# DMA transposes partly moved to TensorE, and output weights loaded in paced pieces

**Profiler page.** How to read it: one execution, slowest core, us unless ns; L and a number is a source line. 1 busy time by engine, 2 the same in 40 slices (tenths; PEclk the granted TensorE clock), 3 DMA queues, 4 the chain that set the end, 5 groups by cost and what they waited for, 6 DMA issues and landing times.

```text
span 2126.6 us, 22668 instructions; the slowest of 8 cores (2099.6 to 2126.6 us)
## 1 busy us (share of the span) xinstructions
PE 1980.2 (93%) x9090; PEld 892.2 (42%) x9090; DVE 802.3 (38%) x854; ACT 729.2 (34%) x640; POOL 105.7 (5%) x180
## 2 busy tenths in 40 slices
PE   0188999999999999999999999999999799999999
PEld 0033444444444444444444444444444344444444
DVE  3665662444551000024333333344441111426664
ACT  3475654333322111134444444444441000102331
POOL 2000010000000000000000000000000000000000
PEclk9999999999999999999999999999999899999999
DMA  9589996433346854121313131322227865646763
GB/s 315 169 204 214 203 193 161 84 70 71 72 78 119 159 119 90 59 55 45 64 41 70 35 70 35 70 40 65 51 44 135 233 196 152 190 155 188 208 189 111
DMA packets 152360, 256.38 MB, mean 121 GB/s; under 512 B 105664, under 2 KB 105792, under 8 KB 136896
## 3 DMA queue, kind: packets, MB, share of 16 engines
q0 software_dynamic: 25344, 165.69, 33.3%
q1 hardware_dynamic: 126912, 89.25, 16.7%
HBM read 218.21 MB, written 85.98 MB: 143 GB/s over the span
## 4 chain that ended last, share of the span: by engine, by line
PE 85%; DMA 10%; DVE 3%; ACT 1%; issue 1%; SPq 0%; POOL 0%; DVEq 0%; ACTq 0%; POOLq 0%
PE pp L478 32%; PE pp L460 25%; PE pp L405 17%; PE pp L488 11%; DMA xqT<-xq 4%; DMA s_x<-xs 1%; DMA xs<-s_x 1%; DMA s_x<-x 1%; DMA wf<-WfT 1%; DVE wf L791 1%; DMA znT<-zn 0%; DMA x<-xN 0%; DVE bst L694 0%; DVE x L728 0%; SPq L261 0%
## 5 line engine op out<-in xcount | busy, mean ns | idle before, releaser
L478 PE MATMUL pp<-u,wgt 128*128 128x512 bf16 x3200 | 690.8, 379 | 0.0
L460 PE MATMUL pp<-znT,wp 128*128 128x512 bf16 x2560 | 553.0, 379 | 4.0 <-DMA wp<-WP 3.4
L478 PEld LDWEIGHTS pp<-u,wgt 128*128 128x128 bf16 x3200 | 313.1, 98 | 377.6
L460 PEld LDWEIGHTS pp<-znT,wp 128*128 128x128 bf16 x2560 | 250.4, 98 | 306.5 <-issue 4.9
L405 PE MATMUL pp<-wq,xqT 128*128 128x512 bf16 x1024 | 233.8, 392 | 28.9 <-DMA xqT<-xq 21.8
L405 PE MATMUL pp<-wr,xqqT 128*128 128x512 bf16 x1024 | 221.3, 379 | 0.6 <-DVE z L737 0.6
L837 DVE TENSOR_SCALAR ge<-ge 128x1024 f32<-128x1024 f32 x40 | 27.8, 695 | 403.5 <-ACT ge L658 403.5
L405 PEld LDWEIGHTS pp<-wq,xqT 128*128 128x128 bf16 x1024 | 102.1, 100 | 160.2 <-issue 48.7
L488 PE MATMUL pp<-wo,gatB 128*128 128x512 bf16 x640 | 143.3, 387 | 15.5 <-DVE xs L853 15.5
L405 PEld LDWEIGHTS pp<-wr,xqqT 128*128 128x128 bf16 x1024 | 100.0, 98 | 121.8 <-issue 1.4
L839 DVE SCALAR_TENSOR_TENSOR ti<-ti,u 128x1024 f32<-128x1024 f32 x40 | 49.0, 1226 | 268.6 <-ACT ti L663 268.6
(11 more groups left out here) (85 smaller groups left out, 1215.8 us busy)
## 6 DMA issues: line engine op xcount, KB each, us to landing
wgt<-WG POOLq DMA_DIRECT2D x20, 1280.0 KB, 9.0
wp<-WP POOLq DMA_DIRECT2D x40, 512.0 KB, 5.6
x<-xN POOLq DMA_DIRECT2D x16, 1024.0 KB, 9.1
wf<-WfT POOLq DMA_DIRECT2D x16, 1024.0 KB, 34.8
s_x<-x POOLq DMA_DIRECT2D x16, 1024.0 KB, 9.8
s_x<-vbo POOLq DMA_DIRECT2D x16, 1024.0 KB, 10.2
xs<-s_x SPq DMA_DIRECT2D x64, 256.0 KB, 4.0
s_x<-xs SPq DMA_DIRECT2D x64, 256.0 KB, 3.8
```

Source lines behind the costliest of these rows:

```text
L460: mm = pe.matmul(M.pp[n % 4][:, q * 512:(q + 1) * 512], M.wp[b % 4][:, i * 128:(i + 1) * 128], M.znT[:, o:o + 512], start=(i == 0), stop=( ...
L478: mm = pe.matmul(M.pp[m % 4][:, q * 512:(q + 1) * 512], M.wgt[b % 2][:, k:k + 128], M.u[c][:, o:o + 512], start=(c == 0), stop=(c == KH - 1))
```

**Timings so far.**

| What | Value |
|---|---|
| Time, median of 3 runs | 2127.09 us |
| Profiled execution: time, span of its slowest core | 2128.16 us, 2126.6 us |
| Busy: TensorE matmul (PE), its weight loads (PEld) | 1980.2 us (93%), 892.2 us (42%) |
| Busy: VectorE (DVE), ScalarE (ACT), GpSimd (POOL) | 802.3, 729.2, 105.7 us |
| Chain that ended last: TensorE, DMA | 85%, 10% of the span |
| TensorE idle ahead of L443 (waits for the weight sums) | 93.9 us |
| One weight load of the first FFN (L405 PEld), mean | 100 ns |
| One weight load of the projections and of the gates | 98 ns |
| ScalarE, one PSUM buffer of 1,024 columns (L649) | 1114 ns |

**Task.**

```python
x = x + 0.5 * ffn(layernorm(x), W)     # first FFN
x = x + attn(layernorm(x), Wl, ...)    # recurrent block
x = x + 0.5 * ffn(layernorm(x), W)     # second FFN, same W

def ffn(x, W):
    alpha = max(mean(abs(W)), 1e-8)
    w_q = clip(round(W / alpha), -1, 1)
    beta = max(max(abs(x), axis=-1) / 127, 1e-8)
    x_q = clip(round(x / beta), -127, 127)
    return einsum('bsi,oi->bso', x_q, w_q) * alpha * beta

def attn(x, ...):                      # hidden width 2560
    left = gelu(x @ Wl + bl)
    conv = causal_conv4(x @ Wr + br)   # one filter per channel
    r, i = sigmoid(conv @ Wa + ba), sigmoid(conv @ Wi + bi)
    log_a = -8 * softplus(-lam) * r
    h[t] = exp(log_a[t]) * h[t-1] + sqrt(1 - exp(2 * log_a[t])) * i[t] * conv[t]
    return (left * h) @ Wo + bo
```

**Modification.** The three first rounded tiles and all sixteen normalised tiles are now turned by TensorE into PSUM, and copied from there by VectorE (`xq_out`) and ScalarE (`zn_out`); rounded tiles 3 to 15 and those of the second FFN are still turned by a DMA. In the first FFN three PSUM buffers rotate for the products from its fifth half-tile on, and the fourth takes the turned tiles. The projection weights 1 to 3 are asked for earlier. The blocks 1 to 3 of `Wo` come in twelve pieces, each asked for after a certain evacuation of the output product. Left out below are the new semaphores, the identity matrix that GpSimd makes, and the renaming of PSUM buffers (`M.pr`) in later stages.

```diff
@@ -51,6 +51,19 @@
 
 
 PROJ = [(0, 0), (1, 0), (0, 1), (1, 1)] + [(b, p) for b in range(2, 40) for p in range(2)]
+
+
+def ffn_bank(f, j, h):
+
+
+    n = 2 * j + h
+    return n if f == 0 and n < 4 else (n - 4) % 3 if f == 0 else n % 4
+
+
+def ffn_free(f, j, h):
+
+    n = 2 * j + h
+    return n - 2 if f == 0 and n >= 7 else 32 * f + n - 3
 
 
 def proj_done(b):
...
@@ -128,6 +142,10 @@
     M.misc = at("misc", 16, F32, 206.5625)
 
     M.pp = [E_(nc.psum_tensor("pp%d" % i, [128, 1024], F32)) for i in range(4)]
+
+
+    M.pr = [M.pp[i] for i in (1, 2, 0, 3)]
+    M.ptr = [p.bitcast(BF16) for p in M.pp]
 
     def sem(name):
         return E_(nc.semaphore(name))
...
@@ -222,6 +244,11 @@
     return (n, 0) if n < 16 else ((n - 16) // 3, 1 + (n - 16) % 3)
 
 
+def turned(f, j):
+
+    return 16 * (13 * f + j + 1 - 3 * (1 - f))
+
+
 def wait_wq(eng, S, c):
 
     if c in MADE:
@@ -255,22 +282,13 @@
         out = M.xqT[f][j % 3][:].rearrange("p (c t) -> p c t", t=128)
         sp.dma_start(out=out, in_=M.xq[f][:], transpose=True).then_inc(S.xq_turned, 16)
 
-    def turn_zn(j):
-        sp.wait_ge(S.zn_done, j + 1)
-        out = M.znT[:].rearrange("p (c t) -> p c t", t=T)[:, :, rows(j)]
-        sp.dma_start(out=out, in_=M.zn[:], transpose=True).then_inc(S.zn_turned, 16)
-
     sp.dma_start(out=M.vecs[:, 0:NVEC], in_=M.vec).then_inc(S.vec_in, 16)
-    for j in range(3):
-        turn_xq(0, j)
     for c in range(KD):
         wait_wq(sp, S, c)
         sp.dma_start(out=M.s_wq[rows(c), :], in_=M.wq[0][c][:]).then_inc(S.wq_st, 16)
     turn_xq(0, 3)
-    for j in range(NTL):
-        if 2 <= j < NTL - 2:
-            turn_xq(0, j + 2)
-        turn_zn(j)
+    for j in range(4, NTL):
+        turn_xq(0, j)
 
     for b in range(KH):
         sp.wait_ge(S.pr_ev, 40 + 2 * b + 2)
...
@@ -350,9 +373,12 @@
         store_x(po, M, S, 0, j)
         if j + NX < NTL:
             load_x(po, M, S, 0, j + NX)
-    po.wait_ge(S.xq_turned, 16 * NTL)
-    for b in (1, 2, 3):
-        load_wp(b)
+        if j == 13:
+            po.wait_ge(S.xq_done, NTL)
+            load_wp(1)
+            load_wp(2)
+        if j == 14:
+            load_wp(3)
     for b in range(4, 40):
         po.wait_ge(S.pr_mm, proj_done(b - 4))
         load_wp(b)
@@ -373,10 +399,13 @@
     def load_wr(c):
         po.dma_start(out=M.wq[1][c][:], in_=M.s_wq[rows(c), :]).then_inc(S.wr_in[c], 16)
 
-    po.dma_start(out=M.wo[1][:], in_=M.WO[1]).then_inc(S.wo_in[1], 16)
-    po.wait_ge(S.g_out, 2 * KH)
-    for k in (2, 3):
-        po.dma_start(out=M.wo[k][:], in_=M.WO[k]).then_inc(S.wo_in[k], 16)
+    for i in range(4):
+        po.wait_ge(S.xs_in[i], 16)
+    for k in (1, 2, 3):
+        for i in range(4):
+            po.wait_ge(S.wo_ev, 4 * (k - 1) + i)
+            o = slice(i * 2560, (i + 1) * 2560)
+            po.dma_start(out=M.wo[k][:, o], in_=M.WO[k][:, o]).then_inc(S.wo_in[k], 16)
     po.wait_ge(S.wq_st, 16 * KD)
     for c in range(5):
         load_wr(c)
@@ -402,13 +431,17 @@
 def tensor_program(pe, M, S):
     def ffn_mm(f, j, h, c, q):
         o = h * 1024 + q * 512
-        return pe.matmul(M.pp[(2 * j + h) % 4][:, q * 512:(q + 1) * 512],
+        p = M.pp[ffn_bank(f, j, h)] if f == 0 else M.pr[ffn_bank(f, j, h)]
+        return pe.matmul(p[:, q * 512:(q + 1) * 512],
                          M.xqT[f][j % 3][:, c * 128:(c + 1) * 128], M.wq[f][c][:, o:o + 512],
                          start=(c == 0), stop=(c == KD - 1))
 
     def ramp(f):
 
-        pe.wait_ge(S.xq_turned, 16 * (16 * f + 2))
+        if f == 0:
+            pe.wait_ge(S.tx_cp, 2)
+        else:
+            pe.wait_ge(S.xq_turned, turned(1, 1))
         for c in range(KD):
             if f == 0:
                 wait_wq(pe, S, c)
@@ -423,41 +456,73 @@
                     if c == KD - 1:
                         mm.then_inc(S.mm_pair, 1)
 
-    def ffn_tile(f, j):
-        pe.wait_ge(S.xq_turned, 16 * (16 * f + j + 1))
-        for h in range(2):
-            pe.wait_ge(S.ev_pair, 32 * f + 2 * j + h - 3)
-            if f == 1 and j == NTL - 1 and h == 1:
-                for q in range(2):
-                    for c in range(KD):
-                        mm = ffn_mm(f, j, h, c, q)
-                    mm.then_inc(S.mm_pair, 1)
-            else:
+    def ffn_half(f, j, h):
+        if f == 0 and j < 3:
+            pe.wait_ge(S.tx_cp, j + 1)
+        else:
+            pe.wait_ge(S.xq_turned, turned(f, j))
+        pe.wait_ge(S.ev_pair, ffn_free(f, j, h))
+        if f == 1 and j == NTL - 1 and h == 1:
+            for q in range(2):
                 for c in range(KD):
-                    ffn_mm(f, j, h, c, 0)
-                    mm = ffn_mm(f, j, h, c, 1)
+                    mm = ffn_mm(f, j, h, c, q)
                 mm.then_inc(S.mm_pair, 1)
-
+        else:
+            for c in range(KD):
+                ffn_mm(f, j, h, c, 0)
+                mm = ffn_mm(f, j, h, c, 1)
+            mm.then_inc(S.mm_pair, 1)
+
+    def flip_xq(j):
+        pe.wait_ge(S.xq_done, j + 1)
+        for c in range(KD):
+            t = pe.transpose(M.ptr[j][:, c * 128:(c + 1) * 128], M.xq[0][:, c * 128:(c + 1) * 128],
+                             M.ident[:])
+        t.then_inc(S.tx_pe, 1)
+
+    def flip_zn(j):
+        pe.wait_ge(S.zn_done, j + 1)
+        if j == 0:
+            pe.wait_ge(S.ev_pair, 4)
+        else:
+            pe.wait_ge(S.tz_cp, 2 * j)
+        for c in range(KD):
+            t = pe.transpose(M.ptr[3][:, c * 128:(c + 1) * 128], M.zn[:, c * 128:(c + 1) * 128],
+                             M.ident[:])
+            if c % 8 == 7:
+                t.then_inc(S.tz_pe, 1)
+
+    pe.wait_ge(S.ident, 2)
+    for j in range(3):
+        flip_xq(j)
     pe.wait_ge(S.consts, 1)
     pe.wait_ge(S.wtot, 1)
-    pe.matmul(M.pp[0][:, 0:1], M.ones[:], misc(M, TOT), start=True, stop=True).then_inc(S.al_mm, 1)
+    pe.matmul(M.pp[3][:, 0:1], M.ones[:], misc(M, TOT), start=True, stop=True).then_inc(S.al_mm, 1)
     pe.wait_ge(S.al_ok, 1)
     ramp(0)
     for j in range(2, NTL):
-        ffn_tile(0, j)
+        ffn_half(0, j, 0)
+        if j == 3:
+            flip_zn(1)
+        ffn_half(0, j, 1)
+        flip_zn(j - 1 if j > 2 else 0)
 
     for n, (b, p) in enumerate(PROJ):
         if p == 0:
             pe.wait_ge(S.wp_in[b % 4], 16 * (b // 4 + 1))
-        if n < 4:
-            pe.wait_ge(S.ev_pair, 29 + n)
-            pe.wait_ge(S.zn_turned, 128 * (p + 1))
+        if n < 3:
+            pe.wait_ge(S.ev_pair, 30 + n)
+            pe.wait_ge(S.tz_cp, 16 * (p + 1))
+        elif n == 3:
+            pe.wait_ge(S.tz_cp, 32)
         else:
             pe.wait_ge(S.pr_ev, n - 3)
         for i in range(KD):
+            if n == 1 and i == 8:
+                flip_zn(NTL - 1)
             for q in range(2):
                 o = i * T + p * 1024 + q * 512
-                mm = pe.matmul(M.pp[n % 4][:, q * 512:(q + 1) * 512], M.wp[b % 4][:, i * 128:(i + 1) * 128],
+                mm = pe.matmul(M.pr[n % 4][:, q * 512:(q + 1) * 512], M.wp[b % 4][:, i * 128:(i + 1) * 128],
                                M.znT[:, o:o + 512], start=(i == 0), stop=(i == KD - 1))
         mm.then_inc(S.pr_mm, 1)
 
...
@@ -506,14 +571,15 @@
     for n in range(8, 64):
         tb, os = wo_tile(n)
         if 16 <= n < 19:
-            pe.wait_ge(S.wo_in[os], 16)
+            pe.wait_ge(S.wo_in[os], 64)
         pe.wait_ge(S.wo_ev, n - 7)
         for c in range(KH):
             wo_mm(n, c)
 
     ramp(1)
     for j in range(2, NTL):
-        ffn_tile(1, j)
+        ffn_half(1, j, 0)
+        ffn_half(1, j, 1)
 
 
 def scalar_program(a, M, S):
@@ -567,9 +633,17 @@
         then(a.activation(out=l2(j, RS2), in_=l2(j, LN2), func=AF.Exp, scale=-0.5))
         then(a.activation(out=l2(j, NB), in_=l2(j, NEGM), func=AF.Identity, scale=l2(j, RS2)))
         if j >= 1:
-            a.wait_ge(S.zn_turned, 16 * j)
+            a.wait_ge(S.tz_pe, 2 * j)
         a.activation(out=M.zn[:], in_=M.x[0][j % NX][:], func=AF.Identity, scale=l2(j, RS2),
                      bias=l2(j, NB)).then_inc(S.zn_done, 1)
+
+    def zn_out(j):
+        z = M.znT[:].rearrange("p (c t) -> p c t", t=T)
+        for q in range(2):
+            a.wait_ge(S.tz_pe, 2 * j + q + 1)
+            a.activation(out=z[:, 8 * q:8 * q + 8, rows(j)],
+                         in_=M.ptr[3][:, half(q)].rearrange("p (c t) -> p c t", t=128),
+                         func=AF.Copy).then_inc(S.tz_cp, 1)
 
     a.wait_ge(S.consts, 5)
     rstd(0)
@@ -608,25 +682,36 @@
             scale(0, 3)
     squares(0)
     normalise(0)
-    for j in range(2, NTL):
+    squares(1)
+    rstd(4)
+    center(0, 4)
+    scale(0, 4)
+    zn_out(0)
+    normalise(1)
+    for j in range(3, NTL):
         squares(j - 1)
         if j + 2 < NTL:
             rstd(j + 2)
             center(0, j + 2)
+        if j == 3:
+            zn_out(1)
         normalise(j - 1)
         if j + 2 < NTL:
             scale(0, j + 2)
+        zn_out(j - 1)
     squares(15)
```

(46 more changed lines are left out.)

**After the run.** Change in run time: -1.4%.

The kernel after the change takes 0.9862 of the time before, with a 95% interval of 0.9833 to 0.9890: 30 us less, 2095 to 2098 us against 2126 to 2128. The prediction was 2083 us, with "faster by over 2%" as the likeliest class; the gain is 1.4%.

The account below looks back on a forecast made before the run. Only three stages could gain; elsewhere TensorE is already full. From 2127 us: minus 26 (start), 6 (first FFN), 3 (projections), 10 (output product) gives 2082, rounded up for new waits to 2083 us, range 2066 to 2104.

Parts of the forecast that it names:

- faster by over 2%: Whole kernel: the likeliest class of the prediction, chance 0.54, against 0.43 for within 2% and 0.03 for slower.
- 26 predicted: Start: mean of the weights known near 68 us instead of 95, with three tiles turned by TensorE: minus 26.
- with half the transposes gone from the queue most of both should go: First FFN: most of the 28.9 us standing and 12.5 us longer matmuls goes, filling after two tiles stays: minus 25.
- plus 19 for the turns: First FFN: 256 turns of 128 columns on TensorE, 54 to 98 ns each, 14 to 25 us: plus 19.
- a fall of 6 was forecast: First FFN, net: minus 25 for waits and slow matmuls, plus 19 for turns on TensorE: minus 6.
- booked at minus 3: Projections: the wait for their weights goes, minus 3 us.
- minus 10 forecast: Output product: pieces let residual tiles pass 5 MB weight loads (15.5 us wait), last piece lands later: minus 10.
- The way to 2140 us: First FFN and weights: sixteen turns each wait some 4 us, paced weights come 10 us late; 64 + 10 eat the gain.

**Why the prediction was wrong in size, and right in its cause.**

**Main cause.** The gain comes from the start. Before, the second rounding of a tile on VectorE stood 38 us behind a DMA transpose of 0.5 MB that ran beside the 16 MB weight load, and the weight sums, for which TensorE waits, stood behind it. With the first three tiles turned on the idle TensorE the sums are complete at 66.40 us instead of 93.57, and the first product comes 26.9 us earlier in the mean of the cores (26 predicted). In kernels with plain copies in place of all DMA transposes, this part of the change with the earlier loads of projection weights took the mean span from 2102.6 to 2073.2 us, and 0.9911 of the original's time to 0.9769: a factor of 0.986, that of the whole change.

A plain copy in 256-byte pieces at the transpose's place held VectorE for 39.03 us, as long as the transpose, so the cause is the sharing of the DMA engines and not the turning. From 30 to 65 us the trace of the slowest core before holds 1,607 packets of the load's queue (1,429 of them of 8 KB) and 1,607 of the transpose, of 256 bytes each: one for one. A transpose has 2,048 such packets; the last of the first transpose and the last of the load both ended at 71.1 us. The Trainium skill, "DMA: Bandwidth & Descriptors", section "Queues, rings and completion order", says that a DMA engine takes its queues in turn, a packet at a time; by that rule a small transfer of many packets goes no faster than the load's packets beside it, and the trace agrees in these counts.

**The step that failed: "with half the transposes gone from the queue most of both should go", minus 25 us, plus 19 for the turns.** "Both" were the 28.9 us for which TensorE stood in the first FFN, 21.8 of them for rounded tiles, and the 12.5 us by which its products took longer than those of the second FFN. Both sizes were read on the slowest core. The eight cores waited 4.3 to 21.8 us for rounded tiles, 11.1 in the mean, and after the change still 8.8; the products took 229.8 us before and 229.9 after, in the mean of the six cores whose traces hold all 1,024 of them. So some 2 us went where 25 were booked. On core 5, the slowest before, 15 went: its waits fell from 28.9 to 17.0 us and its products from 233.8 to 230.7. The excess of the products goes with the waits: on that core the granted clock before was 0.83, 0.83, 0.66 and 0.66 in the stretches of 10 us from 150, 170, 190 and 250 us, in which such waits end, and 1.00 in all others from 100 to 350 us.

The turns cost the low end of what was estimated (0.89 us for sixteen, 14 us for sixteen tiles, full in the stream). So the first FFN grew from 243.2 to 255.1 us in the mean, where a fall of 6 was forecast, and fell by 0.6 on core 5. Between the slowest core before and the slowest after it fell from 258.2 to 251.9, which looks like the forecast and is the choice of core. With copies, putting normalised tiles back on the queue shortened the first FFN by 11.2 us, and turning each of them twice lengthened it by 10.1: TensorE's time is what they cost. With real DMA transposes that step was not run alone, so whether the slowest core would gain or lose by it stays open.

**What the transposes that remain cost.** With copies in place of the 13 DMA transposes left in the first FFN, it took 244.5 us instead of 255.1, and the wait for rounded tiles 1.35 us instead of 8.8. The forecast had given most of this away as won. Half of the 8.8 us is ahead of the last tile: all eight cores wait there, 3.4 to 6.2 us, and none waited there for its transpose before the change. On the slowest core that tile's transpose took 15.70 us; the DMA share is 0.25 from 280 to 290 us and 0.94 from 290 to 300, when the projection weights, now asked for earlier, are loaded. The kernel with copies shows the same: no core waited for the last tile before, and with the changed start and these earlier loads all eight waited, 2.7 to 4.3 us. So the earlier loads, booked at minus 3, seem to cost the first FFN about what they give the projections (4.2 us in the mean). They were not run by themselves.

**Output product: minus 10 forecast, minus 4.9 in the mean, minus 1.5 on core 5.** The direction and the risk were named: the last piece lands near its first use. TensorE waited 10.1 to 19.6 us for residual tiles before, and 8.6 to 16.4 us for weights after. With copies, pacing alone was worth 7.4 us. On the slowest core after, the DMA share from 1590 to 1660 us is 0.91 to 1.04, so that the same bytes still have to arrive before their use. The wait for projection weights went as forecast (3.4 us on the slowest core before, all of it).

**Second FFN: not in the sum.** The slowest core after lost 11.8 us there against the slowest before, 225.5 to 237.3. From its chain, one transpose; then two stretches of the same core, and the second of them on core 0 (busy of PE, PEld, DVE, ACT, POOL; then clock, DMA share, GB/s):

```profile
1916.94 20.85 DMA xqqT<-xqq
...
1920.00:1930.00 10.00, 8.10 (x38) 3.48 (x36) 5.35 (x6) 4.24 (x3) 0.00 (x0) 1.00 0.90 157
1930.00:1940.00 10.00, 1.96 (x5) 0.72 (x6) 2.11 (x3) 0.00 (x0) 1.70 (x2) 0.60 0.78 84
...
1930.00:1940.00 10.00, 9.95 (x47) 4.47 (x47) 7.16 (x9) 2.76 (x2) 1.20 (x2) 1.00 0.89 292
```

One transpose of 20.85 us (the median is 6.6) held TensorE, while that core's DMA engines were busy for 0.78 of the time at only 84 GB/s. Their 256-byte packets took 127 ns each in the mean from 1930 to 1940 us, those of core 0 took 21. The other seven cores took 225.2 to 226.8 us, and no core before took over 226.4, so this one case says little of the change's price; two more cores reach 2094.4 and 2095.3 us without it, by a longer first FFN and output product. Its cause is open.

**The sum.** From the slowest core before to the slowest after: minus 27.2 (start), 6.3 (first FFN), 3.4 (projections), 5.7 (output product), plus 11.8 (second FFN), together minus 30.8, against minus 45 in the sum forecast. On core 5 alone, which nearly sets the time after as well, it is minus 31.3, with the first FFN 5 us and the output product 8 us short of the forecast. In the mean of the cores it is minus 22.6: the slowest core before had more to win than the others.

**The way to 2140 us that the prediction named** was a wait of 4 us for a late normalised tile at each of sixteen turns, and weights 10 us late. On the sum of 2082 us these would give 2156, not 2140. The first did not come: each core waited at most once for a normalised tile, 0 to 3.8 us. The second did, 8.6 to 16.4 us, in place of the wait for residual tiles.

**What to carry to other kernels.**

A small DMA of many packets that shares the engines with a long load can end with the load, so what stands behind it in an engine's order waits for the whole load; turn or move such tiles with an engine that is idle then. The same turn in a stage where TensorE is full costs nearly its whole length (with copies in place of DMA transposes, 14.3 us of second turns lengthened the mean span by 12.1 us), and pays only if it removes a longer wait on every core: read the wait on all cores, not on the slowest, before booking it as a gain. Splitting a load lets others pass, but where DMA is full the wait can pass to the load itself, as here from residual tiles to weights. A load that is asked for earlier lands beside other transfers: look at what waits for those.

**What the runs showed of the hardware that was not expected.**

Plain copies in the same small pieces made the first FFN 15 us shorter than DMA transposes before the change (243.2 to 228.1) and 10.6 shorter after it (255.1 to 244.5), though at the start both took as long. With copies the first FFN was also nearly equal on all cores (227.5 to 229.7 us) where with transposes it ran from 235.7 to 258.2. The DMA packets show where the time went: before the change, from 135 to 330 us, a 256-byte packet of the transposes took 23.7 to 29.5 ns in the mean of a core, one of the copies 18.3 to 19.1 (the median is 18 in both). So a few slow packets make the difference, and the four cores with the slowest (26.6 to 29.5) are the four with the longest first FFN (244.5 to 258.2). Why some packets of a transpose take so long is not settled.

Sixteen turns of 128 x 128 in TensorE's stream added 0.89 us, 56 ns each, at a granted clock of 1.00 from 150 to 288 us, and the weight loads of 98 ns did not show: that is the low end of the 14 to 25 us that the prediction allowed for 256 of them.
